# Low-rank folds in row groups, zero matmuls at the start, probabilities scaled by ScalarE and new engine orders in a two-layer transformer kernel

**Profiler page.** How to read it: one execution, slowest core, us unless ns; L and a number is a source line. 1 busy time by engine, 2 the same in 40 slices (tenths; PEclk the granted TensorE clock), 3 DMA queues, 4 the chain that set the end, 5 groups by cost and what they waited for, 6 DMA issues and landing times.

```text
span 261.6 us, 5540 instructions; the slowest of 8 cores (258.1 to 261.6 us)
## 1 busy us (share of the span) xinstructions
PE 238.5 (91%) x1886; PEld 198.6 (76%) x1886; DVE 199.2 (76%) x661; ACT 148.1 (57%) x378; POOL 50.8 (19%) x82
## 2 busy tenths in 40 slices
PE   0999589999999879999999999997999999999995
PEld 0388457766778546899989988975666778999995
DVE  3568896999999997266768776547499699989842
ACT  1223747896898597863429842486746753452520
POOL 1244544475688320002000000000000000000000
PEclk9997959999999999999999999999999999999999
DMA  6996055002021599322000110070133000000000
GB/s 118 295 232 228 3 160 192 3 0 81 4 84 30 150 319 313 144 68 108 0 0 3 31 33 0 0 318 5 43 75 129 1 3 0 0 4 0 23 1 20
DMA packets 5937, 21.06 MB, mean 81 GB/s; under 512 B 1485, under 2 KB 2870, under 8 KB 5014
## 3 DMA queue, kind: packets, MB, share of 16 engines
q1 hardware_dynamic: 4686, 10.99, 15.0%
q0 software_dynamic: 864, 9.24, 10.1%
q10 hardware_dynamic: 360, 0.49, 0.7%
HBM read 19.53 MB, written 0.26 MB: 76 GB/s over the span
## 4 chain that ended last, share of the span: by engine, by line
PE 58%; DVE 24%; issue 7%; ACT 7%; DMA 2%; POOL 0%; ACTq 0%; DVEq 0%
PE bank L642 10%; DVE probs L1291 7%; PE bank L475 7%; PE bank L480 6%; PE bank L477 6%; PE bank L476 6%; DVE nmax L1283 5%; PE bank L846 4%; PE bank L703 3%; PE bank L734 3%; PE bank L748 2%; DVE rope_area L1229 2%; PE bank L492 2%; DMA aT_area<-in_lora_b 2%; PE bank L586 2%
## 5 line engine op out<-in xcount | busy, mean ns | idle before, releaser
L1007 ACT ACTIVATE h_area<-bank,b 128x256 f32<-128x256 f32 x64 | 25.3, 479 | 24.4 <-PE bank L642 15.4
L968 ACT ACTIVATE probs<-bank,nmax 128x256 f32<-128x256 f32 x64 | 29.8, 476 | 10.5 <-DVE nmax L1283 10.5
L1291 DVE TENSOR_SCALAR probs<-probs,rsums 128x256 f32<-128x256 f32 x64 | 31.6, 535 | 1.1
L642 PE MATMUL bank<-w,h_area 128*128 128x128 f32 x256 | 32.4, 278 | 0.0
L642 PEld LDWEIGHTS bank<-w,h_area 128*128 128x128 f32 x256 | 30.1, 192 | 1.1 <-issue 0.4
L1042 ACT ACTIVATE k_area<-bank,b 128x256 f32<-128x256 f32 x34 | 15.8, 474 | 22.2 <-PE bank L477 19.5
L475 PE MATMUL bank<-xT_l,w_h 128*128 128x256 f32 x88 | 26.6, 302 | 0.2
L477 PE MATMUL bank<-xT_h,w_h 128*128 128x256 f32 x88 | 25.4, 289 | 0.0
L480 PE MATMUL bank<-ident,probs 128*128 128x128 f32 x128 | 20.5, 291 | 4.4 <-DVE probs L1291 3.3
L480 PEld LDWEIGHTS bank<-ident,probs 128*128 128x128 f32 x128 | 14.3, 145 | 9.5 <-DVE probs L1291 5.9
L1283 DVE TENSOR_REDUCE nmax<-bank 128x2 f32<-128x512 f32 x32 | 21.3, 679 | 0.0
(11 more groups left out here) (208 smaller groups left out, 557.0 us busy)
## 6 DMA issues: line engine op xcount, KB each, us to landing
stage<-in_w SPq DMA_DIRECT2D x4, 544.0 KB, 4.9
w_h<-in_w POOLq DMA_DIRECT2D x1, 2176.0 KB, 17.7
stage<-in_w SPq DMA_DIRECT2D x4, 512.0 KB, 6.8
w<-in_w SPq DMA_DIRECT2D x1, 2048.0 KB, 15.3
w_0h<-in_w POOLq DMA_DIRECT2D x1, 2048.0 KB, 10.2
w_0l<-in_zeros POOLq DMA_DIRECT2D x1, 2048.0 KB, 10.1
wqkv<-in_zeros POOLq DMA_DIRECT2D x1, 1536.0 KB, 16.5
w<-in_w SPq DMA_DIRECT2D x1, 1088.0 KB, 12.2
```

The costliest lines, as they stand in the source:

```text
L642: mm = pe.matmul(bank[4 + ee % 2][:, t * D:(t + 1) * D], hT[:, (ee % 2) * 4 + c, t * P:(t + 1) * P], w2_0[:, 4 * (ee % E0) + c, :], start= ...
L968: act.activation(prob[:, i % 4, t, :], s_bank(i)[:, t * S:(t + 1) * S], ACT.Exp, bias=nmax[:, i % 4, t:t + 1], accum_out=psums[:, i % 4, t ...
L1007: act.activation(hT[:, c % 8, :], bank[n % 2][:, c % 2 * S:(c % 2 + 1) * S], ACT.Gelu, bias=b1_0[:, c % C0:c % C0 + 1]).then_inc(hid0_read ...
L1291: dve.tensor_scalar(prob[:, i % 4, t, :], prob[:, i % 4, t, :], rsums[:, i % 4, t:t + 1], None, ALU.mult).then_inc(prob_ready, 1)
```

**Old kernel.**

- runs, us: 262.8, 262.36, 282.67
- profiled execution, us: 263.35
- its span on the slowest core, us: 261.6 (other cores 258.1 to 260.4)
- mean granted TensorE clock: 0.98 (one core 0.987)

**Task.**

```python
x = x + attn0(layernorm(x))     # 16 heads of 64, 4 key/value heads, rope, low-rank q, k, v, o
x = x + moe0(layernorm(x))      # 8 experts, top 2, exact gelu
x = x + attn1(layernorm(x))     # per token, 16 heads
x = x + moe1(layernorm(x))      # 32 experts, top 4 in groups, silu gate, one shared expert

def _lora_proj(x, W, A, Bm):    # RANK = 8, LORA_SCALE = 2
    return x @ W.T + x @ A.T @ Bm.T * LORA_SCALE
def attn0(x, ...):              # x: (16, 256, 128) float32
    q, k, v = (_lora_proj(x, W, A, B) for W, A, B in (q's, k's, v's))
    q, k = rope(q), rope(k)
    attn = softmax(q @ k.T * HD ** -0.5)
    return _lora_proj(attn @ v, Wo, oA, oB)
```

**Change tried.**

- `fold_w`: the low-rank matrices come as four blocks of 8 rows, one for each piece of the weights, at partitions 0, 32, 64 and 96, and the products are made piece by piece from these row groups in banks 0, 1, 2 and 4. They were three matmuls with 24 rows.
- Four matmuls of zeros by zeros (256 columns) stand ahead of everything on TensorE.
- The fold into the output projection: both halves are made early, ScalarE copies them out with the scale, GpSimd adds them. VectorE did it.
- Probabilities: ScalarE multiplies them by the inverse of their sums; VectorE only inverts. In return VectorE copies the transposed probabilities out of PSUM.
- The keys' scale HD ** -0.5 sits in a second rope table, which ScalarE makes once. The high parts of roped blocks after the first three are made by GpSimd instead of ScalarE, the low ones of keys by GpSimd instead of VectorE.
- All four orders are new, for all layers.

```diff
-ROPED = (("k", 0), ("q", 0), ("q", 1), ...
-NFAST, NFASTW = 2, 1
+ROPED = (("q", 0), ("k", 0), ("q", 1), ...
+NFAST, NFASTW = 3, 0
+WARM = 4
+RANKS_OF = ((1, 0, 128), (0, 128, 512), (2, 512, 768), (1, 768, 896), (0, 896, 1536))
 WPIECES = ((0, 256), (256, 256), (512, 512), (1024, 512))
+FOLDW_BANK = (0, 1, 2, 4)
 TENSOR_ORDER = (
-    "foldw*3 xT0 roped*4 foldo values foldo roped scores roped scores roped scores turnp*2 xT0 scores turnp outs "
+    "foldw*2 foldo foldw*2 xT0 foldo roped*5 values scores roped scores roped xT0 scores roped turnp*2 scores "
...
 SCALAR_ORDER = (
-    "highw*3 high values high*3 highw high exps*3 high exps high probT*2 exps probT pair exps probT*2 high exps "
+    "highw foldo*2 highw ropek highw high*2 values high highw exps*3 scale*2 exps scale*2 exps*3 pair exps scale "
...
 VECTOR_ORDER = (
-    "side0*8 side1 side0 sumw side0 side1 side0 sumw side0 loww side0 side1 side0 side1 sumw side1 spin side1 "
-    "spin sum spin foldo spin lowk sum foldo low spin side1 sumw max spin side1 max side1 max side1 max side1*2 "
+    "side0*11 sumw side0 side1*3 side0 sumw side1 side0 side1*2 sumw*2 spin*4 side1 sum*3 low spin low side1*2 "
+    "low side1 max*2 spin side1 max side1 spin inv*2 side1*2 inv max*2 probT inv probT spin max inv max spin max "
...
 POOL_ORDER = (
-    "loww*2 sum*2 low*2 sum loww low sum*2 load0 low sum low sum low sum low sum*2 low low1*3 sum low1 low sum "
+    "loww*3 load0 loww sum high low sum*2 high*2 low sum*2 high low*2 foldo*2 high sum*2 low sum high*2 low*2 "
...
                 def fold_w(n):
-                    pe.wait_ge(lora_loaded, 32)
-                    pe.matmul(bank[n][:, :], lora_a, lora_b[:, 512 * n:512 * (n + 1)], start=True, stop=True)\
-                        .then_inc(wq_psum, 1)
+                    first, width = WPIECES[n]
+                    rows = slice(32 * n, 32 * n + RANK)
+                    pe.wait_ge(lora_loaded, 16 * len(WPIECES))
+                    for which, begin, end in RANKS_OF:
+                        c0, c1 = max(begin, first), min(end, first + width)
+                        if c0 < c1:
+                            mm = pe.matmul(bank[FOLDW_BANK[n]][:, c0 - first:c1 - first],
+                                           lora_w[rows, which * D:(which + 1) * D],
+                                           lora_w[rows, 3 * D + c0 - first:3 * D + c1 - first], start=True, stop=True)
+                    mm.then_inc(wq_psum, 1)
...
+                pe.wait_ge(zeroed, 6)
+                for _ in range(WARM):
+                    pe.matmul(bank[7][:, 0:S], cw1[:, 0, :], cw1[:, :, :].rearrange("p t c -> p (t c)"), start=True,
+                              stop=True)
...
             def _(act):
-                act.dma_start(lora_a, a["lora_a"]).then_inc(lora_loaded, 16)
-                act.dma_start(lora_b, a["lora_b"]).then_inc(lora_loaded, 16)
+                for n, (_, width) in enumerate(WPIECES):
+                    act.dma_start(lora_w[32 * n:32 * n + RANK, 0:3 * D + width], a["lora_w"][n, :, 0:3 * D + width])\
+                        .then_inc(lora_loaded, 16)
...
+                def scale_rope():
+                    act.wait_ge(rope_loaded, 16)
+                    act.activation(rope[:, 1, :], rope[:, 0, :], ACT.Copy, scale=float(HD ** -0.5))...
+                def copy_fold(half):
+                    act.wait_ge(fold_psum, half + 1)
+                    act.activation(wo_fold[half], bank[5 + half][:, :], ACT.Copy, scale=float(LORA_SCALE))...
...
-                def copy_probT(i):
-                    act.wait_ge(probT_psum, i + 1)
...
+                def scale_prob(i):
+                    act.wait_ge(rsum_ready, i + 1)
+                    for t in range(T):
+                        act.activation(prob[:, i % 4, t, :], prob[:, i % 4, t, :], ACT.Copy,
+                                       scale=rsums[:, i % 4, t:t + 1]).then_inc(prob_ready, 1)
...
+                def high_part(r):
+                    pool.wait_ge(*summed(r))
...
+                    pool.tensor_copy(high_low(r)[:, 0, :], rope_sum[:, r % 4, :]).then_inc(high_ready, 1)
+                def fold(half):
+                    pool.wait_ge(fold_copied, half + 1)
+                    pool.wait_ge(wo0_loaded, 16)
+                    w = wo0[:, 4 * half:4 * half + 4, :].rearrange("p c d -> p (c d)")
+                    pool.tensor_tensor(w, w, wo_fold[half], ALU.add).then_inc(wo_folded, 1)
...
+                def copy_probT(i):
+                    dve.wait_ge(probT_psum, i + 1)
+                    if i >= 4:
+                        dve.wait_ge(pair_psum, (i - 4) // 2 + 1)
+                    dve.tensor_copy(probT[:, i % 4, :, :].rearrange("p k s -> p (k s)"), bank[4 + i % 2][:, :])\
+                        .then_inc(probT_ready, 1)
...
-                def normalise0(i):
+                def invert0(i):
                     dve.wait_ge(exp_ready, 2 * (i + 1))
+                    if i >= 4:
+                        dve.wait_ge(prob_ready, 2 * (i - 3))
                     dve.reciprocal(rsums[:, i % 4, :], psums[:, i % 4, :]).then_inc(rsum_ready, 1)
-                    dve.wait_ge(rsum_ready, i + 1)
-                    for t in range(T):
-                        dve.tensor_scalar(prob[:, i % 4, t, :], prob[:, i % 4, t, :], rsums[:, i % 4, t:t + 1],
-                                          None, ALU.mult).then_inc(prob_ready, 1)
```

More of the change, by code:

```diff
@@ new lines @@
+    "turnp*2 roped outs roped scores outs roped turnp*2 roped turnp*2 outs values scores*2 turnp*2 outs roped "
+    "scores roped outs turnp*2 roped scores roped outs turnp*2 roped scores*2 turnp*2 roped outs turnp*2 roped "
+    "outs roped scores outs turnp*2 project0 turnp scores*2 turnp project0 turnp*2 outs scores outs turnp*2 outs "
[11 rows of a table added]
+SCALAR_ORDER = (
+    "highw foldo*2 highw ropek highw high*2 values high highw exps*3 scale*2 exps scale*2 exps*3 pair exps scale "
+    "pair scale*3 exps*2 values scale*2 pair exps*4 pair scale*3 pair exps scale exps pair exps*2 scale*4 exps*2 "
+    "pair exps pair exps scale*3 exps*2 scale*3 exps*2 scale pair exps scale pair exps scale pair scale exps*2 "
+    "pair scale*2 exps pair exps scale pair scale up0*2 pair up0*2 pair langs0 experts0 up0*16 langs0 experts0 "
[3 rows of a table added]
@@ L121 @@
-    "low1 low sum*2 low low1*2 sum low1*2 low sum low1*2 low sum*2 low low1 low low1*5")
+    "loww*3 load0 loww sum high low sum*2 high*2 low sum*2 high low*2 foldo*2 high sum*2 low sum high*2 low*2 "
+    "low1*5 sum*2 high low high*2 low*2 sum high low1*3 sum low high sum low1*2 high sum high low*2 sum*2 low1*2 "
+    "high*2 sum low*2 low1*5 high low*2")
 def pieces_of(order):
@@ L205, in transformer_layers @@
         k_area = sb("k_area", [P, T * NH1 * PAD1 * 2])
-        rope, rope_sum = k_area[:, 0:2 * S], k_area[:, 2 * S:5 * S].rearrange("p (n s) -> p n s", n=3)
+        rope = k_area[:, 0:4 * S].rearrange("p (n c) -> p n c", n=2)
+        rope_sum = k_area[:, 4 * S:8 * S].rearrange("p (n s) -> p n s", n=4)
         kT_area = sb("kT_area", [P, NS * 2 * 2 * S], F32R)
@@ L227, in transformer_layers @@
         wq_raw = h_area[:, 0:NQKV0]
+        wo_fold = [h_area[:, NQKV0:NQKV0 + 512], v_area[:, T * NKV * HD:NS * T * NKV * HD]]
         gate_t = sb("gate_t", [P, 12, T, E1])
@@ L278, in transformer_layers @@
         spread_loaded, y_stored = signal("spread_loaded"), signal("y_stored")
-        zeroed, wq_psum, wq_summed, wq_high, wq_fast, wq_low, low_made, fold_psum, wo_folded = map(signal, (
-            "zeroed", "wq_psum", "wq_summed", "wq_high", "wq_fast", "wq_low", "low_made", "fold_psum", "wo_folded"))
+        zeroed, wq_psum, wq_summed, wq_high, wq_fast, wq_low, low_made, fold_psum, fold_copied, wo_folded = map(signal, (
+            "zeroed", "wq_psum", "wq_summed", "wq_high", "wq_fast", "wq_low", "low_made",
+            "fold_psum", "fold_copied", "wo_folded"))
         dve_own, pool_own = signal("dve_own"), signal("pool_own")
@@ L373, in split @@
         def split(r):
[L375 to L378, removed]
+            return (low_fast, r + 1) if r < NFAST else (low_ready, r + 1 - NFAST)
         def roped_of(what, s, n):
@@ L489, in fold_w @@
                 def fold_w(n):
-                    pe.wait_ge(lora_loaded, 32)
-                    pe.matmul(bank[n][:, :], lora_a, lora_b[:, 512 * n:512 * (n + 1)], start=True, stop=True)\
-                        .then_inc(wq_psum, 1)
+                    first, width = WPIECES[n]
[8 more added lines that the diff above has]
+                    mm.then_inc(wq_psum, 1)
                 def fold(half):
                     pe.wait_ge(lora_o_loaded, 32)
[L498 to L501, removed]
                     for j in range(4):
                         c = (4 * half + j) * P
-                        mm = pe.matmul(bank[6][:, j * D:(j + 1) * D], lora_oa[:, c:c + P], lora_ob, start=True,
```

(116 more changed lines are left out.)

52 lines of the change are left out of this document (16 added, 36 removed), and 50 rows, old and new, of tables (SCALAR_ORDER, TENSOR_ORDER, VECTOR_ORDER).

**Outcome.** Change in run time: -5.3%.

| | before | after |
|---|---|---|
| time, us (median; range) | 263.06 (262.36 to 282.67) | 249.16 (248.38 to 249.29) |
| ratio, 95% interval | | 0.9473 (0.9450 to 0.9497) |
| profiled execution, us | 263.35 | 249.06 |
| span of the slowest core, us | 261.6 | 247.3 |
| granted clock, mean of a core | 0.980 to 0.987 | 0.972 to 1.0 |

The kernel is 13.9 us faster. (The 282.67 us of before is one disturbed execution, which the ratio leaves out.) The page after, cut as that of before was: busy time of each engine, then the 40 slices (now 6.2 us each), then groups.

A forecast was written before the change was run, and what follows sets the result against it. It took VectorE, full in the first attention, as the bound, with TensorE setting the pace afterwards. From 262.8 us it took 3 for the start and 5.5 for the first attention: 254.3 us, between 248.5 and 260.5.

The forecast's parts named there:

- VectorE is full, the chain runs through its scaling and maxima: First attention, 27 to 100 us: VectorE busy 19.08 and 19.68 us of 20; the change relieves it of about 14 in 73.
- TensorE then sets the pace: First attention: with VectorE relieved and ScalarE not full, TensorE becomes the engine that limits; no size of its own.
- Its idle time is what can be had, 5.5 us with part of the half clock: TensorE, 27 to 100 us: about 8 us idle, mostly 28 to 34 us, plus part of the half clock; gain 5.5 us.
- ScalarE stays near 16.5 us of 20: First attention: ScalarE gives up 17.3 us of copies and 5.5 us of high parts, takes 62 scalings, 26 us.
- The way to no gain: First attention: waits move to the ScalarE-VectorE round, TensorE idles, late orders undo the start's gain: 264 us; within 2%: 0.22.
- Of the folds and the clock 3 us: Start: folds in four row groups take 1.8 us, zeros may bring 2.4 GHz forward; 3 us gained of 3.7 and 3.
- After 108 us only orders change: nothing: Behind the first attention: TensorE is almost full and only orders change, so no gain.

**Why the prediction was right, and where not.**

The forecast was 254.3 us, with 248.5 to 260.5 as range; 249.16 was measured. The direction and the stage were right, the sizes were not: the forecast gave 3 us to the start, 5.5 to the first attention and nothing to the rest. The runs show about nothing for the start, 10.0 us for the first attention and 4.0 us for the late orders. That the sum still fell within the range, near its lower end, is partly luck: the 3 us wrongly given to the start made up for part of what was missing in the other two.

These sizes are worked out so. With the scaling of probabilities left out of the kernel before, the last output matmul of the first attention came at 97.2 instead of 107.2 us: 10.0 us. In the kernel after it comes at 95.6 us, but 20 matmul records fewer have passed by then, and at 0.115 us a record they are 2.3 us. So all the rest of the change ahead of that mark cost 0.7 us. Behind the mark the kernel after needs 150.6 us, and with the old orders there, for the same 1219 records, 154.6 us. 10.0 and 4.0 less 0.7 are the 13.3 us by which the span shrank.

**The main cause.** In the kernel before, VectorE held the first attention, and above all by scaling the probabilities. With those 64 instructions left out, and every order as it was, the kernel took 253.5 instead of 262.7 us. The same 553 matmul records from the first to the last outputs took 63.6 instead of 70.8 us, with TensorE never idle. The change takes the scaling off VectorE, and TensorE passes that stretch at the same pace: 517 records in 59.5 us, 0.115 us each in both runs, against 0.128 before. But handing the scaling to ScalarE pays only with orders made for it, and in full only with the high parts off ScalarE. With the exchange of scaling and copies alone in the kernel before, the time was 273.5 us, 10.8 more than before. With all work on its new engines but the old orders in the middle of the attention it was 262.9 us, so the new order is worth 13.7 us there. With the high parts of the roped blocks back on ScalarE it was 253.5 us, so their move to GpSimd is worth 4.3 us. These sums overlap and aren't to be added. The moved steps were placed by hand in the runs with old orders, at the times at which the trace of before has them; other placements weren't tried, so that 13.7 us is what this placement costs against the new orders, not a bound for every order. Leaving the scaling out also takes a step out of the round from exponentials to transposes. No run parts that from the time on VectorE, but the exchange alone, which frees VectorE and keeps the step, shows that the freed time by itself was not enough.

**"VectorE is full, the chain runs through its scaling and maxima": right.** VectorE had 38.8 of 40 us between 50 and 90 us, and has 35.1 after. The relief was said to be 14 us in 73; between 24 and 100 us busy time fell from 71.4 to 61.3 us, 10 us. The copy was priced with ScalarE's 605 ns and takes VectorE 685 ns.

**"TensorE then sets the pace": right.** TensorE is busy 39.2 of 40 us between 50 and 90 us and passes 356 records where it passed 331. With the scaling left out it passes 358.

**"Its idle time is what can be had, 5.5 us with part of the half clock": the step that failed by size.** Idle time of TensorE between 24 and 100 us fell from 8.6 to 3.0 us, as reckoned, though only 3.4 us of it had lain from 28 to 34 us and not most. What the forecast set too low is what lies in the busy time. From the first scores to the last outputs, the same 627 records kept TensorE busy for 76.9 us before and for 72.4 us with the scaling left out, beside 8.3 and 2.3 us idle (medians of the cores).

Part of that is the clock. The granted clock was at half there for 6.8 to 10.2 us before (median 9.9), for 2.5 us in the median with the scaling left out, and after for 3.4 us on three cores and not at all on five. What it costs can be read from cores of one run. After, the three take 72.1 us over this stretch and the five 70.9 us. Before, two cores with 6.8 us of it between the first and the last outputs take 73.6 us there, the six with 1 to 2 us take 70.5 to 70.9. By these two rates the 7.3 us less at half clock are worth 2.6 to 3.8 us, an estimate. The clock is partly an effect: on the slowest core it fell in before at 33 us, after six microseconds of TensorE half idle, from 28 to 34 us. No run held one apart from the other.

The last steps of the attention run on VectorE beside the layer norm's chain, and together they fill it in both kernels. TensorE passed 65 records in 10 us there before and 88 after (first line before, second after: length, then busy us and instructions of TensorE, its weight loads, VectorE, ScalarE and GpSimd, granted clock, DMA share, GB/s):

```profile
90.00:100.00 10.00, 7.92 (x65) 5.19 (x66) 9.69 (x37) 8.32 (x29) 1.67 (x7) 1.00 1.04 316
80.00:90.00 10.00, 9.65 (x88) 6.75 (x86) 9.62 (x33) 10.00 (x38) 1.67 (x7) 1.00 1.04 322
```

The Trainium skill, page "Perfetto Trace Analysis", section "Identifying the Most-Contended Engine", says that matmul busy time is a poor measure of how near TensorE is to its limit, and that the share of peak arithmetic and the busy share of weight loads are to be used instead. The trace agrees: between 50 and 90 us TensorE's matmuls were busy 94% of the time before and 98% after, a rise by 4%, and weight loads 72% and 76%, a rise by 6%, while the records that passed rose by 8%.

**"ScalarE stays near 16.5 us of 20": wrong.** It has 18.2 and 20.0 us in the two windows of 20 us from 50 to 90 us. The scaling was priced with the 419 ns of a plain copy and takes 527 ns, 28.0 us in all, and the stage in which it lies is shorter. So ScalarE had no margin left, and the move of the high parts, which the forecast only booked as time given up, carries 4.3 of the 13.9 us.

**The way to no gain, with the round from ScalarE over VectorE and back in a fixed order: it is real.** The forecast named it at 264 us and gave it little weight. With the old order in the middle it happens, at 262.9 us. That the new orders were made for the new division decides this case, and the profile of before doesn't show it. The forecast also had the late orders give time back on this way; they gained time.

**"Of the folds and the clock 3 us": wrong.** Three steps failed. The four folds took 3.11 us when they stood together, not 1.8 (5.48 before). In the new order a half of the output fold stands between them, and waits for a load until 9.7 us on the slowest core; the first roped block starts at 16.2 us instead of 12.9. And moving that fold back, which started the roped blocks at 11.0 us, didn't bring the first scores forward (25.0 against 24.3 us) nor the end (250.2 us), so the early time is given back to the output fold and its copies, which must be done somewhere ahead of the second roped block. The zeros brought no earlier rise of the clock: without them the kernel takes 249.8 us, and blocks at 2.4 GHz begin at 21.1 instead of 20.8 us. The row from which the forecast took the clock was of the slowest core; there they began at 20.6 us, on the other seven cores at 15.5 to 17.4.

**"After 108 us only orders change: nothing": wrong.** From the last outputs to the end the kernel gained 1.7 us although 20 matmul records more are left for that stretch. With the orders of the kernel before behind the new attention the kernel took 253.7 us, 4.5 more, and the stretch 154.6 us instead of 150.6.

**What to carry to other kernels.**

Where one engine is full through a stage, leave the suspected work out once: that gives the gain to be had (here 9.2 us) before anything is moved, and shows the pace of the next engine. Then price the receiving engine with its own instruction of that form, and see what must leave it: here ScalarE, which takes 527 ns for what was priced at 419, ended full even with the high parts gone. With engines that follow fixed lists, a step moved to another engine needs new lists for all of them; the same division of work gave 249 us with one order and 263 to 276 us with others. And count the work between two marks before comparing their distance: of the 11.3 us by which the stretch of outputs shrank here, 4.1 us were matmuls that now stand elsewhere.

**What the runs showed of the hardware that was not expected.**

- VectorE's scaling of 128x256 in SBUF had a median of 354 ns and a maximum of 1725 ns. Over all cores of the profiled run of before, the 280 of them that overlap a GpSimd operation by more than 50 ns took 689 ns in the mean; the other 232 took 348 ns, and none of these more than 356. With VectorE scaling under the new orders it was 675 ns for 306 and 350 ns for 206. Rows of VectorE's and of GpSimd's timeline in before:

```profile
65.58 0.62 DVE L1291 TENSOR_SCALAR probs<-probs,rsums 128x256 f32<-128x256 f32 x2
...
81.92 1.09 DVE L1291 TENSOR_SCALAR probs<-probs,rsums 128x256 f32<-128x256 f32 x2
...
82.02 0.84 POOL L1104 TENSOR_TENSOR w_l<-k_area,w_l 128x256 fp32r<-128x256 f32 x1 [0.21 <-ACT w_l L958]
```

  The first pair takes 0.62 us, the second, beside GpSimd's 0.84 us, takes 1.09 us. VectorE's copies out of PSUM have no such spread: 671 to 692 ns for 32 of them in after, with GpSimd busier. The Trainium skill, page "SBUF — State Buffer", section "SBUF: two separate sides", says that VectorE in its two-port modes and GpSimd take turns on one pair of ports, each holding it for a whole instruction. The trace agrees, and it makes part of the scaling a wait: the 64 instructions add up to 34.2 us on the slowest core, and at 348 ns each they would be 22.3 us, an estimate. So VectorE was full partly because it stood beside GpSimd. No run kept the scaling on VectorE with GpSimd quiet.
- On ScalarE a copy of 128x256 in SBUF with a scale for each partition takes 509 ns in the median; the plain rounding copy of the same shape takes 416 ns.
- GpSimd rounds 128x256 in 403 ns, but takes about 740 ns for the sum or the difference of two such tiles.
- The granted clock stood at 1.00 in windows in which blocks of 256 columns took 0.21 us and in others in which they took 0.12 us. In after, two of the eight cores show 0.5 over such a slow stretch (8.1 to 21.8 us on one), the others 1.00 at the same pace. The length of the blocks, not the column of the clock, showed which of 1.2 and 2.4 GHz TensorE ran at in the first 21 us.
